# Turned one-hots of the attention's first pass, compared directly from spread rows of the step table

## The chip, the cores and the metric

The kernel runs on one core of one Trainium2 chip. The metric is the device time of one execution in microseconds (us). An execution has five engines that run their own instruction streams and meet at semaphores: TensorE (PE, with its weight loads PEld), VectorE (DVE), ScalarE (ACT), GpSimd (POOL) and SyncE (SP), which here only issues DMAs.

## The reference, cut to what matters

Four graph layers run one after the other over 3125 nodes and 53125 edges sorted by destination. The second layer is an attention over the edges:

```
scores = sum over d of q[row] * k[col] / sqrt(16)      # 8 heads, 16 features each
smax   = segment_max(scores, col);  exp = exp(scores - smax[col])
ssum   = segment_sum(exp, col);     alpha = exp / (ssum[col] + 1e-8)
out    = segment_sum(v[row] * alpha, col)
```

The change is in the first pass of this layer, which makes the scores. `q` and `v` of an edge's source node are fetched from memory by index. `k` of its destination node is picked from the chip's own memory by a product with a one-hot matrix.

## The kernel before, in words

The edges are handled in 440 steps of 128 edges; all edges of a step go to one window of 128 destination nodes. Column s of the table `dloc` (line 1028) holds, for the 128 edges of step s on the 128 partitions, the place of the destination in its window. Four steps are a group (U = 4), ten groups a body (UNROLL = 10), and eleven bodies the whole, so a pass has 110 groups, numbered 0 to 109. Buffers go round in a ring of five groups (RING = 5), and I call five groups a half body. `over_bodies` (line 369) writes the first and the last body out and loops over the nine between.

The first pass (`attend`, one function on each engine) does this for group g:

- POOL issues four indirect gathers (line 671), one per step, of the `q` and `v` rows of 128 source nodes, into one of five slots of `gath`. In every fifth group from the second body on, one of the four is left out, and its rows are picked by TensorE instead (`select_nodes` on DVE, line 1236, makes a wide one-hot, `pick_nodes` on PE, line 2016, does 25 products of it spread over four groups, ACT copies the result, line 1649). For that SP fetches a row of `pick_src` (line 556). A gather into a slot waits until the slot's old group is multiplied (`a_prod`) and parked.
- SP stores the `v` part of each gathered group to memory (`park`, line 560).
- DVE makes the one-hots of group g+1 (`make_onehot`, line 800): for each of the four steps one compare of the row 0..127 with one column of `dloc`. Edges lie on partitions, nodes along the row.
- PE turns these four one-hots (`turn`, line 1991, by the helper at line 1749), and ACT copies the result from PSUM into `onehotT` (line 1636), so that nodes lie on partitions.
- PE multiplies `onehotT` with the window's `k` (line 2031), which gives `k` of each edge. DVE multiplies this with the gathered `q` (line 1253) and sums over features (line 1256).

After the last group DVE makes `key` from `dloc` (line 1282) and adds it to the scores (line 1286), PE turns them (line 1881), and DVE scans them (line 1291) for the segments' maxima. POOL, once its last gather of the pass is issued, goes on with two large additions of bias rows (lines 743 and 744) that are needed much later; they wait for nothing of this pass.

Before the pass, in 152 rounds (`ROUNDS`), PE sums adjacency one-hots while small pieces of work are put between (`beside_round` on DVE, PE and ACT): the step tables near round 26, the rows for later picks (`spread_rows`, `rows_evacuated`) near rounds 27 and 28, a first normalisation from round 30 on. SP stores the sums of each round (line 537) into memory out of three staging buffers, and stores `edge_src` and `pick_src` at round 30.

Each engine takes its instructions strictly in the order in which its function is written; nothing reorders them.

## Time and profile before

| | |
|---|---|
| three runs | 2099.79, 2100.21, 2100.69 us; median 2100.21 |
| the profiled execution | 2100.49 us, its span 2098.9 us, mean granted TensorE clock 0.892 |
| busy share of the span | PE 78%, PEld 70%, DVE 69%, POOL 42%, ACT 25% |
| DMA | 259.14 MB, mean 123 GB/s |
| the first pass | from the first gather at 516.62 us to the `key` operation at 1078.87 us |

The span runs from the first to the last instruction; the execution's own time is 1.59 us longer. A busy share is an average over stages with different limits, so what follows goes by stretches of the span. The page's 40 slices are 52.5 us each.

### The profile page before, as it was taken

The numbers are of one execution on the slowest core, as the hardware profiler recorded it, in microseconds if no ns is written. First come the engines' busy times: TensorE is split into PE (matmuls) and PEld (weight loads), VectorE is DVE, ScalarE is ACT, GpSimd is POOL, SyncE is SP. The second block draws the span as 40 slices with busy tenths as digits, with TensorE's granted clock in tenths as the row PEclk, the third lists the DMA queues.
The fourth block names the chain that finished last, engine by engine and source line by source line (L and its number), as shares of the span: only waits on it lengthen the run. The fifth ranks groups of instructions, "written<-read, shape, count | busy, mean of one in ns | idle before, by whom it ended". The sixth has DMA issues, their size and how long they took to land.

```text
span 2098.9 us, 40566 instructions
## 1 busy us (share of the span) xinstructions
PE 1646.9 (78%) x11849; PEld 1479.2 (70%) x11850; DVE 1445.9 (69%) x2965; ACT 532.7 (25%) x1085; POOL 882.8 (42%) x890
## 2 busy tenths in 40 slices
PE   4554799996577788877844868859988988899886
PEld 2333688885466777777734867559988888888885
DVE  5755688857566655566579887487767777667774
ACT  1234333334211111111102676530011111111112
POOL 1000000001777777777722640100007777777773
PEclk9855799998789999999976998879999999999998
DMA  3112455532555555555521775004434444434442
GB/s 86 63 52 79 161 166 171 170 113 71 150 152 166 163 163 162 157 165 165 161 64 41 228 206 154 1 1 126 142 110 122 120 118 120 115 111 120 116 116 70
DMA packets 291216, 259.14 MB, mean 123 GB/s; under 512 B 34039, under 2 KB 270358, under 8 KB 290854
## 3 DMA queue, kind: packets, MB, share of 16 engines
q1 hardware_dynamic: 256742, 173.57, 27.3%
q0 software_dynamic: 34368, 84.21, 14.7%
q8 instruction: 60, 0.98, 0.2%
q14 instruction: 46, 0.38, 0.1%
HBM read 187.46 MB, written 70.19 MB: 123 GB/s over the span
## 4 chain that ended last, share of the span: by engine, by line
PE 54%; DVE 15%; issue 13%; POOL 12%; ACT 3%; DMA 2%; DVEq 0%; POOLq 0%; SPq 0%; ACTq 0%
POOL gath L671 11%; PE ps L2016 11%; PE ps L1925 6%; PE ps L1947 6%; PE ps L2127 5%; PE ps L1868 5%; PE ps L2031 4%; PE ps L1749 4%; PE ps L2138 3%; DVE onehot L1071 2%; DVE onehot L800 1%; DVE scratch L1291 1%; DMA gath<-h_rows,idx_stage 1%; PE ps L2153 1%; PE ps L2106 1%
## 5 line engine op out<-in xcount | busy, mean ns | idle before, releaser
L671 POOL DMA_INDIRECT gath<-qv_rows,idx_stage x420 | 405.4, 965 | 635.9 <-DMA qv_rows<-qkv 508.3
L671 POOL DMA_INDIRECT gath<-h_rows,idx_stage x385 | 377.2, 980 | 341.2 <-DMA h_rows<-h 224.2
L2138 PE MATMUL ps<-h,scratch 128*128 128x128 f32 x2750 | 328.4, 281 | 4.3 <-DVE scratch L1490 3.8
L2138 PEld LDWEIGHTS ps<-h,scratch 128*128 128x128 f32 x2750 | 324.2, 198 | 5.4 <-DVE scratch L1490 4.8
L800 DVE TENSOR_SCALAR onehot<-iota_node,dloc 128x128 f32<-128x128 f32 x1124 | 261.9, 311 | 16.6 <-PE ps L1868 14.9
L2016 PE MATMUL ps<-qkv,scratch 128*128 128x256 f32 x1000 | 255.4, 411 | 0.0
L1490 DVE TENSOR_TENSOR scratch<-score,ps 128x3200 f32<-128x3200 f32 x55 | 191.7, 3487 | 91.5 <-PE ps L2153 88.1
L2016 PEld LDWEIGHTS ps<-qkv,scratch 128*128 128x128 f32 x1000 | 204.4, 212 | 29.0
L1253 DVE TENSOR_TENSOR hT<-ps,gath 128x512 f32<-128x512 f32 x110 | 75.8, 689 | 190.1 <-PE ps L2031 174.0
L1613 ACT ACTIVATE qkv<-ps 128x800 uint16 x152 | 127.2, 837 | 267.1 <-PE ps L1947 267.1
L1636 ACT ACTIVATE hT<-ps 128x512 f32<-128x512 f32 x111 | 66.3, 597 | 416.5 <-PE ps L1749 416.5
L1071 DVE TENSOR_TENSOR onehot<-iota,score 128x1024 f16<-128x1024 f16 (+1 forms) x254 | 151.4, 637 | 26.5 <-PE ps L1947 24.6
L1749 PE MATMUL ps<-ident,onehot 128*128 128x128 f32 x444 | 79.3, 308 | 115.0 <-DVE onehot L800 114.9
L2153 PE MATMUL ps<-onehot,gath 128*128 128x128 f32 x880 | 125.3, 293 | 55.2 <-DVE onehot L800 35.1
L1731 ACT ACTIVATE gath<-gath 128x512 f32<-128x512 f32 x110 | 68.9, 630 | 390.5 <-DVE gath L1514 390.1
L1925 PE MATMUL ps<-h,qkv 128*128 128x129 f32 x1250 | 161.9, 281 | 0.1
L1947 PE MATMUL ps<-onehot 128*128 128x100 f16 x816 | 109.7, 236 | 64.7 <-DVE onehot L1071 40.6
L2153 PEld LDWEIGHTS ps<-onehot,gath 128*128 128x128 f32 x880 | 110.7, 201 | 63.9 <-issue 62.6
L1925 PEld LDWEIGHTS ps<-h,qkv 128*128 128x128 f32 x1250 | 148.7, 193 | 0.5 <-DVE qkv L475 0.3
L2127 PE MATMUL ps<-scratch,qkv 128*128 128x128 f32 x1250 | 142.2, 277 | 6.8 <-DVE qkv L475 6.3
L2127 PEld LDWEIGHTS ps<-scratch,qkv 128*128 128x128 f32 x1250 | 141.4, 194 | 7.5 <-DVE qkv L475 6.9
L1947 PEld LDWEIGHTS ps<-onehot 128*128 128x128 f16 x816 | 78.6, 102 | 96.4 <-issue 75.8
(312 smaller groups left out, 2263.9 us busy)
## 6 DMA issues: line engine op xcount, KB each, us to landing
gath<-sums_rows SPq DMA_DIRECT2D x200, 200.0 KB, 2.8
sums_rows<-qkv SPq DMA_DIRECT2D x152, 200.0 KB, 1.9
v_park<-gath SPq DMA_DIRECT2D x110, 256.0 KB, 3.3
gath<-v_park SPq DMA_DIRECT2D x110, 256.0 KB, 3.3
gath<-in_edge_attr SPq DMA_DIRECT2D x440, 64.0 KB
gath<-qv_rows,idx_stage POOLq DMA_INDIRECT x420
gath<-h_rows,idx_stage POOLq DMA_INDIRECT x385
score<-edge_src SPq DMA_DIRECT2D x55, 64.0 KB, 2.9
```

The source lines that it names most:

```text
L671: pool.indirect_dma_start(gath[:, i, 0:width], None, table[:, :], bass.IndirectOffsetOnAxis(ap=idx_stage[:, j // RING, i:i + 1], axis=0)). ...
L800: i = v.tensor_scalar(dst[:, u * P:(u + 1) * P], numbers[:, :], dloc[:, bass.DynSlice(g_expr * U + u, 1)], None, ALU.is_equal)
L1071: return v.tensor_tensor(dst.rearrange("p (u j k) -> p u j k", u=PER, k=2), iota16[:, 0:n].rearrange("p (j k) -> p j k", k=2).unsqueeze(1) ...
L1490: v.tensor_tensor(sel_home[home].rearrange("p (b e) -> p b e", b=NW), row.unsqueeze(1).to_broadcast([P, NW, P]), node_of_ps.unsqueeze(2).t ...
L1613: a.activation(stage_u16[r % STAGES_U].rearrange("p (k c) -> p k c", k=2), ps[:, bass.DynSlice(at, 2 * BANK)].rearrange("p (k c) -> p k c" ...
L1749: return pe.matmul(dst, src, ident[0:src.shape[0], 0:src.shape[0]], start=True, stop=True, is_transpose=True, **kw)
L1925: i = pe.matmul(ps[:, at:at + D + 1], adj[w % 2][:, b * P:(b + 1) * P], h_one[:, b, :], start=b == 0, stop=b == NW - 1)
L1947: i = pe.matmul(ps[:, bass.DynSlice(at, GW)], lanes16[r % PAIRS][:, u * P:(u + 1) * P], places16[r % PAIRS][:, u * GW:(u + 1) * GW], start ...
L2016: i = pe.matmul(ps[:, at:at + 2 * D], pick_home[place][:, b * P:(b + 1) * P], qkv3[:, b, 0:2 * D], start=b == 0, stop=b == NW - 1)
L2127: i = pe.matmul(ps[:, w * P:(w + 1) * P], adj[w % 2][:, b * P:(b + 1) * P], w3(bufA)[:, b, :], start=b == 0, stop=b == NW - 1)
L2138: i = pe.matmul(ps[:, B7:B7 + D], sel_home[home][:, b * P:(b + 1) * P], h[:, b, :], start=b == 0, stop=b == NW - 1)
L2153: i = pe.matmul(acc[:, bass.DynSlice(at[u], P)], gath[:, j % RING * U + u, D:2 * D], onehot[:, j % RING, u * P:(u + 1) * P], start=False, ...
```

## The change

The one-hot that PE needs has nodes on partitions: entry (n, e) is 1 where edge e goes to node n. The change compares it in this form. For that the table `dloc` is turned once, early: PE turns its four blocks of 128 columns (`turn_steps`, after round 29), DVE clamps the result to -1..128 and writes it as f16 (`rows_of_steps`, after round 32), and SP stores it to the new memory tensor `dst_rows` (after round 34) and waits for that. In the pass, SP fetches for every group one row of 512 f16 numbers spread over all 128 partitions (`spread_rows_of`, 128 KB written to the chip's memory), four groups ahead: groups 0 to 3 before the `qv_rows` stores, group g+4 at the head of `park` of group g, once the compare of group g-1 is done. DVE then makes `onehotT` of a group with one compare of this row with the partition's own number (`turned_onehot`). PE's `turn` and ACT's `turn` of every group are gone, and so are DVE's four compares of a group. The later passes keep `make_onehot`.

```diff
+        dst_rows = nc.dram_tensor("dst_rows", [4 * P, P], F16, kind="Internal").ap()
...
+        dst_stage = score[:, 2 * FS:2 * FS + 2 * P].bitcast(F16)
+        dst_spread = [onehot[:, j, 0:U * P // 2].bitcast(F16) for j in range(RING)]
...
+                if r == AFTER_TABLES + 14:
+                    sp.wait_ge(sem("params_ready"), 7)
+                    sp.dma_start(dst_rows.rearrange("(c s) e -> s c e", s=P), dst_stage.rearrange("s (c e) -> s c e", e=P)).then_inc(sem("table_stored"), 16)
+                    sp.wait_ge(sem("table_stored"), 48)
...
+            by_group = dst_rows.rearrange("(g u) e -> g (u e)", u=U)
+
+            def spread_rows_of(g, slot):
+                sp.dma_start(dst_spread[slot], by_group[bass.DynSlice(g, 1), :].rearrange("a e -> (a e)").partition_broadcast(P)).then_inc(sem(f"ring_in{slot}"), 16)
+            sp.wait_ge(sem("selected"), ROUNDS)
+            for g in range(RING - 1):
+                spread_rows_of(g, g)
             store_rows(qv_rows, qkv3, sem("qv_out"), 0, 2 * D)
...
             def park(k, j, first, last):
+                if not (last and j + RING - 1 >= UNROLL):
+                    if not (first and j == 0):
+                        hold(sp, sem("a_onehotT"), k * UNROLL + j, "sp")
+                    spread_rows_of(k * UNROLL + j + RING - 1, (j + RING - 1) % RING)
...
+            def rows_of_steps():
+                v.wait_ge(sem("steps_by_tensor"), 7)
+                v.tensor_scalar(dst_stage, ps[:, B7:B7 + 4 * P], -1.0, float(P), ALU.max, ALU.min).then_inc(sem("params_ready"), 1)
...
-            make_onehot(onehot[:, 0, :], 0, sem("a_onehot"))
+            def turned_onehot(g, slot, k, first):
+                hold(v, sem(f"ring_in{slot}"), (k * (UNROLL // RING) + first) * 16, "v")
+                v.tensor_scalar(onehotT[:, g, :], dst_spread[slot], lane[:, 0:1], None, ALU.is_equal).then_inc(sem("a_onehotT"), 1)
+
+            turned_onehot(0, 0, 0, 1)
...
-                if not (first and j < RING - 1):
-                    hold(v, sem("a_turned"), g + 2 - RING, "v")
-                make_onehot(onehot[:, (j + 1) % RING, :], g + 1, sem("a_onehot"))
+                if not (last and j == UNROLL - 1):
+                    if not (first and j == 0):
+                        v.wait_ge(sem("a_k"), g)
+                    turned_onehot((j + 1) % 2, (j + 1) % RING, k, (j + 1) // RING + 1)
...
-            def turn(g, sl):
-
-                a.wait_ge(sem("a_turned"), g + 1)
-                a.activation(onehotT[:, sl, :], ps[:, sl * BANK:(sl + 1) * BANK], ACT.Copy).then_inc(sem("a_onehotT"), 1)
...
-                turn(k * UNROLL + j + 1, (j + 1) % 2)
...
+            def turn_steps():
+                pe.wait_ge(sem("params_ready"), 6)
+                for c in range(4):
+                    i = pe.matmul(ps[:, B7 + c * P:B7 + (c + 1) * P], dloc[:, c * P:(c + 1) * P], ident[:, :], start=True, stop=True)
+                i.then_inc(sem("steps_by_tensor"), 1)
...
-                turn(g + 1, (j + 1) % 2, (j + 1) % RING)
```

How TensorE's row changes, in the loop over the middle bodies, between two pieces of a pick (`hT` holds `onehotT`, `scratch` the wide one-hot of the pick; the instructions named ISA only set addresses). Before:

```order
L2016 MATMUL ps<-qkv,scratch 128x256 x6
L1746 ISA
L2031 ISA
L2031 MATMUL ps<-qkv,hT 128x128
L2031 ISA
L2031 MATMUL ps<-qkv,hT 128x128
L2031 ISA
L2031 MATMUL ps<-qkv,hT 128x128
L2031 ISA
L2031 MATMUL ps<-qkv,hT 128x128
L1749 MATMUL ps<-ident,onehot 128x128 x4
L2016 MATMUL ps<-qkv,scratch 128x256 x6
```

The same place in the changed kernel (lines are shifted by the change):

```order
L2044 MATMUL ps<-qkv,scratch 128x256 x6
L1774 ISA
L2059 ISA
L2059 MATMUL ps<-qkv,hT 128x128
L2059 ISA
L2059 MATMUL ps<-qkv,hT 128x128
L2059 ISA
L2059 MATMUL ps<-qkv,hT 128x128
L2059 ISA
L2059 MATMUL ps<-qkv,hT 128x128
L2044 MATMUL ps<-qkv,scratch 128x256 x6
```

The four turns between the products of `k` and the next piece of the pick are gone; the pick's products now follow at once.

VectorE's row at the end of the pass, its last three groups and what follows. Before:

```order
L800 TENSOR_SCALAR onehot<-iota_node,dloc 128x128 x4
L1253 TENSOR_TENSOR hT<-ps,gath 128x512
L1256 TENSOR_REDUCE score<-hT 128x32
L800 TENSOR_SCALAR onehot<-iota_node,dloc 128x128 x4
L1253 TENSOR_TENSOR hT<-ps,gath 128x512
L1256 TENSOR_REDUCE score<-hT 128x32
L1282 TENSOR_SCALAR key<-dloc 128x448
L1286 TENSOR_TENSOR scratch<-score,key 128x512 x7
```

The same place in the changed kernel (the compare reads the spread rows, which lie in the tile `onehot`, and writes `onehotT`, in `hT`):

```order
L1264 TENSOR_SCALAR hT<-onehot,lane 128x512
L1289 TENSOR_TENSOR hT<-ps,gath 128x512
L1292 TENSOR_REDUCE score<-hT 128x32
L1289 TENSOR_TENSOR hT<-ps,gath 128x512
L1292 TENSOR_REDUCE score<-hT 128x32
L1318 TENSOR_SCALAR key<-dloc 128x448
L1322 TENSOR_TENSOR scratch<-score,key 128x512 x7
```

One compare of 512 columns stands where four of 128 stood, and the last group has none ahead of it (before, a group past the last was compared too).

SyncE's row at the head of the last body, before, is ten stores in a row:

```order
L560 DMA v_park<-gath 512x1x128 x10
L574 DMA gath<-v_park 128x4x128 x10
```

In the changed kernel each of the first six has the fetch of the spread row of the group four further on ahead of it:

```order
L565 DMA onehot<-dst_rows 128x512
L585 DMA v_park<-gath 512x1x128
L565 DMA onehot<-dst_rows 128x512
L585 DMA v_park<-gath 512x1x128
...
L565 DMA onehot<-dst_rows 128x512
L585 DMA v_park<-gath 512x1x128 x5
L599 DMA gath<-v_park 128x4x128 x10
```

So SP's queue now carries two transfers for each group, the fetch first and then the store.

## Rows read from the trace of the kernel before

**Rows 1.** Gathers, 600 to 1040 us: min/median/max ns; idle before: us, times
```profile
L671 POOL DMA_INDIRECT gath<-qv_rows,idx_stage x352: 942/946/1047, 600.0 to 1040.0; - x176
  issue: 98.4, 323
```

**Rows 2.** Timeline of POOL: start us, length us, what [idle before it <-releaser]
```profile
621.38 0.94 POOL L671 DMA_INDIRECT gath<-qv_rows,idx_stage  x1 [0.30 <-issue]
...
1002.32 0.95 POOL L671 DMA_INDIRECT gath<-qv_rows,idx_stage  x1 [0.30 <-issue]
```

**Rows 3.** Timeline of all engines, one half body near 800 us
```profile
791.61 0.94 POOL L671 DMA_INDIRECT gath<-qv_rows,idx_stage  x1 [0.30 <-issue]
798.86 3.48 DVE L1236 TENSOR_TENSOR scratch<-pick_row,ps 128x3200 f32<-128x3200 f32 x1
802.25 0.87 DVE L800 TENSOR_SCALAR onehot<-iota_node,dloc 128x128 f32<-128x128 f32 x4
803.18 1.12 PE L1749 MATMUL ps<-ident,onehot 128*128 128x128 f32 x4 [3.62 <-DVE onehot L800]
```

**Rows 4.** Chain of waits in order of time (start us, us, what), 480 to 1110 us
```profile
804.30 3.69 PE ps L2016 x12
...
828.18 3.70 PE ps L2016 x12
833.21 2.59 PE ps L2016 x12
...
1070.56 0.44 PE ps L1749 x4
```

**Rows 5.** Timeline of the pass's first body (group 6) and of group 55
```profile
553.08 1.02 POOL L671 DMA_INDIRECT gath<-qv_rows,idx_stage  x1 [0.30 <-issue]
556.11 0.69 DVE L1253 TENSOR_TENSOR hT<-ps,gath 128x512 f32<-128x512 f32 x1 [2.84 <-issue]
809.00 0.69 DVE L1253 TENSOR_TENSOR hT<-ps,gath 128x512 f32<-128x512 f32 x1 [3.56 <-PE ps L2031]
```

**Rows 6.** Timeline of the pass's end
```profile
1049.34 13.76 DVE L800 TENSOR_SCALAR onehot<-iota_node,dloc 128x128 f32<-128x128 f32 x1
1049.70 6.44 POOL L743 TENSOR_TENSOR h<-h,rows 128x3200 f32<-128x3200 f32 x1
1056.08 6.93 POOL L744 TENSOR_TENSOR x<-x,rows 128x3200 f32<-128x3200 f32 x1
1077.43 0.69 DVE L1253 TENSOR_TENSOR hT<-ps,gath 128x512 f32<-128x512 f32 x1
1078.87 0.38 DVE L1282 TENSOR_SCALAR key<-dloc 128x448 f32<-128x448 f32 x1
```

**Rows 7.** Timeline where VectorE and the gathers meet
```profile
569.23 3.88 DVE L1061 TENSOR_TENSOR keep<-scratch 128x3583 bf16<-128x3583 f32 x1
569.46 4.47 POOL L671 DMA_INDIRECT gath<-qv_rows,idx_stage  x1 [0.30 <-issue]
...
591.50 1.08 DVE L1228 TENSOR_SCALAR hT<-keep 128x3586 bf16<-128x3586 bf16 x1
591.75 1.65 POOL L671 DMA_INDIRECT gath<-qv_rows,idx_stage  x1 [0.30 <-issue]
...
603.79 1.01 POOL L671 DMA_INDIRECT gath<-qv_rows,idx_stage  x1 [0.30 <-issue]
...
1026.19 0.96 POOL L671 DMA_INDIRECT gath<-qv_rows,idx_stage  x1 [0.30 <-issue]
```

**Rows 8.** Timeline of the rounds, round 30 on TensorE
```profile
141.17 1.15 PE L1947 MATMUL ps<-onehot 128*128 128x100 f16 x8 [1.26 <-ACT qkv L1613]
```

**Rows 9.** Timeline of TensorE at the lower clock: eight and twelve records
```profile
528.54 2.07 PE L2031 MATMUL ps<-qkv,hT 128*128 x8 [1.21 <-ACT hT L1636]
1064.65 5.02 PE L2016 MATMUL ps<-qkv,scratch 128*128 128x256 f32 x12
```

**Rows 10.** The page's DMA issues: KB each, us from issue to landing
```profile
score<-edge_src SPq DMA_DIRECT2D x55, 64.0 KB, 2.9
```

More of the change, by code:

```diff
@@ L208, in gnn_kernel @@
         iota_node = sb("iota_node", [P, P])
-        dloc = sb("dloc", [P, NSP])
+        dloc = sb("dloc", [P, 4 * P])
         key = sb("key", [P, NSP])
@@ L262, in gnn_kernel @@
         B6 = 6 * BANK
+        dst_stage = score[:, 2 * FS:2 * FS + 2 * P].bitcast(F16)
+        assert 2 * FS + 2 * P <= NS * HEADS and NS <= 4 * P
+        dst_spread = [onehot[:, j, 0:U * P // 2].bitcast(F16) for j in range(RING)]
         gath_u16 = gath[:, :, :].rearrange("p a b -> p (a b)").bitcast(U16)
@@ L411, in slot_uses, with before_values @@
             return k * (UNROLL // RING) + j // RING + 1
+        ROWS_IN = (NG // RING) * 16
+        def before_values(j):
+            return ROWS_IN if j < RING else 0
         def value_in(j):
@@ L729, in _ @@
             pool.wait_ge(sem("step_tables"), 4)
-            pool.wait_ge(sem("table_stored"), 7 * 16)
+            pool.wait_ge(sem("table_stored"), 8 * 16)
             gather(0, qv_rows, 2 * D, sem("a_prod"), parked=True)
@@ L756, in _ @@
             pool.tensor_tensor(w3(bufA), w3(bufA), rows[:, 3:4, :].to_broadcast([P, NW, D]), ALU.add).then_inc(sem("x1_bf2"), 1)
-            pool.wait_ge(sem("table_stored"), 12 * 16)
+            pool.wait_ge(sem("table_stored"), 13 * 16)
             gather(1, h3_rows, D, sem("e_added"))
@@ L824, in _ @@
             v.wait_ge(sem("consts"), CONSTS)
-            step(v.memset(dloc[:, NS:NSP], -1.0))
+            step(v.memset(dloc[:, NS:4 * P], -1.0))
             step(v.memset(key[:, NS:NSP], -2e6))
@@ L1101, in beside_round @@
                     rows_evacuated()
+                if r == AFTER_TABLES + 12:
+                    rows_of_steps()
                 for p in range(len(PARTS)):
@@ L1279, in bank_of @@
                 return a[:, b * BANK:(b + 1) * BANK].rearrange("p (t r e) -> p t r e", t=BT, e=HEADS)
-            step(v.tensor_scalar(key[:, :], dloc[:, :], -1e5, NONE, ALU.is_lt, ALU.mult))
+            step(v.tensor_scalar(key[:, :], dloc[:, 0:NSP], -1e5, NONE, ALU.is_lt, ALU.mult))
             settle()
@@ L1366, in weigh @@
                     make_onehot(onehot[:, j % RING, :], g, sem("c_onehot"))
-                hold(v, value_in(j), (k + 1) * 16, "v")
+                hold(v, value_in(j), before_values(j) + (k + 1) * 16, "v")
                 v.tensor_tensor(values[j].rearrange("p u (e d) -> p u e d", d=HD),
@@ L1512, in add_edges @@
                 v.wait_ge(sem(f"gathered{j % RING}"), edges_gathered(k, j))
-                v.wait_ge(sem(f"ring_in{j % RING}"), BODIES * 16 + slot_uses(k, j) * 16 * U)
+                v.wait_ge(sem(f"ring_in{j % RING}"), ROWS_IN + BODIES * 16 + slot_uses(k, j) * 16 * U)
                 v.tensor_tensor(ring[j % RING], ring[j % RING], gath_lo[j % RING], ALU.add).then_inc(sem("e_added"), 1)
@@ L1631, in _ @@
                 a.activation(*qkv_move(NW + w), ACT.Copy).then_inc(sem("k_out"), 1)
-            def turn(g, sl):
-                a.wait_ge(sem("a_turned"), g + 1)
-                a.activation(onehotT[:, sl, :], ps[:, sl * BANK:(sl + 1) * BANK], ACT.Copy).then_inc(sem("a_onehotT"), 1)
-            turn(0, 0)
             def attend(k, j, first, last):
@@ L1916, in beside_round @@
                     spread_rows()
+                if r == AFTER_TABLES + 9:
+                    turn_steps()
             def multiply_blocks(w, blocks):
@@ L1986, in _ @@
                 project(i_)
-            def turn(g, sl, j):
-                pe.wait_ge(sem("a_onehot"), g + 1)
-                for u in range(U):
-                    i = transpose(ps[:, sl * BANK + u * P:sl * BANK + (u + 1) * P], onehot[:, j, u * P:(u + 1) * P])
-                i.then_inc(sem("a_turned"), 1)
             def count_segments():
@@ L2003, in _ @@
             pe.wait_ge(sem("k_out"), NW)
-            turn(0, 0, 0)
             PICK_BLOCKS = {RING - 1: range(0, 6), 0: range(6, 12), 1: range(12, 18), 2: range(18, NW)}
@@ L2045, in _ @@
             over_bodies(pe, attend)
-            pe.wait_ge(sem("a_onehotT"), NG + 1)
             for b in range(LB):
```

## The prediction, written before the changed kernel was run

> **What bounds the kernel now.** I read four views in this order. The page puts 54% of the chain that ended last on TensorE and only 11% on the gathers (line 671), which invites the reading that TensorE bounds the first pass and that taking work off it pays one to one. Second, the gathers by themselves [rows 1]: 352 of them between 600 and 1040 us, a median of 0.946 us each, and before nearly every one an idle time of 0.30 us that waits for nothing (98.4 us over 323 of them). So POOL never stops. Third, two points of POOL's timeline [rows 2]: the first gather of group 20 at 621.38 and that of group 100 at 1002.32 us are 16 half bodies apart, 380.94 / 16 = 23.81 us for a half body of 19 gathers. Fourth, the chain in order of time [rows 4]: the first piece of a pick starts at 804.30 and the next at 828.18 us, 23.88 us per half body. Two queues thus run at the same pace by coincidence, POOL alone and TensorE with DVE, and neither waits for the other. What ties them is only the lag: group 6's product starts at 556.11, 2.0 us after the end of its last gather (553.08 + 1.02 = 554.10), which is about what the data need to land [rows 5], while group 55's last gather starts at 791.61 and ends at 792.55 [rows 3] and its product starts at 809.00 [rows 5], 16.5 us later. About 14 us of that lag is not needed.
>
> The lag is paid at the end of the pass [rows 6]. POOL is through with its last gather and starts its two bias additions at 1049.70; they end at 1056.08 + 6.93 = 1063.01. A compare of DVE (line 800, 0.22 us each in the x4 row of rows 3: 0.87 / 4) that starts at 1049.34 lasts 13.76 us, to 1063.10. DVE was shut out for both additions, with four groups still to do, and `key` starts at 1078.87. From there to the scans nothing of this pass runs beside.
>
> **The change, part by part.**
>
> *TensorE and ACT in the pass.* Per group the turns go: 0.44 us of the chain [rows 4]. In four of the five groups of a half body that is 4 x 0.44 = 1.8 us. In the fifth, DVE's wide one-hot ends at 798.86 + 3.48 = 802.34 and the pick starts only at 804.30, because four compares and the turns stand ahead of it [rows 3, 4]; now the pick needs the wide one-hot alone: 1.96 us. The chain's half body becomes 23.88 - 3.7 = 20.2 us against POOL's 23.81. So the lag of 14 us melts at 3.6 us per half body and is gone after four of the 19 half bodies left. From then on the pass runs at POOL's pace, which nothing that goes away touches. ACT's copies (line 1636) were waited for only through this same chain, so they count for nothing of their own.
>
> *The pass's end.* The last group's product can start about 2.0 us after the last gather ends at 1049.7, so near 1051.7; `key` follows the start of the last product by 1078.87 - 1077.43 = 1.44 us [rows 6], so DVE reaches it near 1053.1. The compare for the last group stands before the product of group 108, near 1044.5, so POOL's additions do not meet it. But `key` is the same kind of operation as the compare that was shut out [rows 6], so I let it wait until 1063.05, and after it line 1286. Gain: 1078.87 - 1063.05 = 15.8 us. What is late next is POOL's second addition. The bounds: 0, if the lag is kept, and 1078.87 - 1053.1 = 25.8 us, if `key` and line 1286 are not shut out.
>
> *DVE's compare.* Four of 0.22 us go, one of 512 columns comes. Line 1282 does 448 columns in 0.38 us [rows 6], against 0.22 for 128: 0.165 us for 320 columns, so 512 take about 0.42 us; above, 0.69 us as the product of 512 columns [rows 5]. The gain of 0.45 us per group lies beside POOL's pace: nothing. But the new compare meets the gathers. A DVE operation of 3.88 us stretched a gather to 4.47, and one of 1.08 us (line 1228, one source, as the new compare) stretched one to 1.65 [rows 7]. Both gathers end 0.82 us after the DVE operation does (573.93 and 573.11; 593.40 and 592.58), where a free one takes 0.946 [rows 1]: so there seems to be a moment, 0.12 us into a gather, that it cannot pass while such an operation runs. Beside the short compares the longest gather was 1.047 [rows 1]; 22 of the 352 were over 0.955 us, the first and the last of them in rows 7, by 0.06 on average, together 1.2 us. That fits if a compare of 128 columns shuts POOL out for about 0.1 us only. The new one would for about 0.3 us. If the two meet by chance, each costs 0.3 x 0.3 / (2 x 1.25) = 0.036 us, 110 of them 4.0 us; less the 1.5 us of the old: +2.5. It adds to the pass directly, as POOL is its pace. The bounds: -1.5, if they never meet, and 110 x 0.3 = 33 us, if each meets. For the second speaks that with no lag left DVE's compare stands at a fixed place behind a landing, so they may meet always or never.
>
> The Trainium skill ("SBUF — State Buffer", section "Who interferes with whom") says that a single-source DVE operation in a two-port mode holds the port pair it shares with GpSimd for its whole length and the other blocks fully. The trace agrees for the long one (1.08 us; gather 1.65 us). By that rule each compare would hold 0.42 us, which by chance meetings is 110 x 0.42 x 0.42 / 2.5 = 7.8 us, an estimate from the page's rule and the durations above, in place of 4.0.
>
> *SP.* `park` of a group gets a fetch ahead of it (128 KB) and a wait for the compare of the group before. Behind that wait are the store of `v` and, through it, the gather five groups on. The wait cannot bind: that gather also waits for the product of the group parked, which comes two groups later than the compare. A fetch of half the size lands in 2.9 us [rows 10]; this one is issued four groups, 4 x 23.81 / 5 = 19 us, ahead of its use. Nothing, bounds 0 and two such landings at the pass's start, 5.8 us. The 110 x 128 KB = 14 MB more of traffic meet a POOL whose pace is its own issue, so I take nothing for them.
>
> *The rounds.* `turn_steps` is eight records of 128 columns on PE, 2.07 us at the low clock that TensorE has there, as in rows 9. PE stands idle for 1.26 us after the round before [rows 8], so 0.8 remain. `rows_of_steps` is one operation over 512 columns from PSUM, as the product is, 0.69 [rows 5]. Together +1.5, bounds 0 and 2.8 us. SP's wait for its store of `dst_rows` (about 3 us, by rows 10) lies behind three staging buffers, one for each round of at least 1.15 + 1.26 = 2.4 us [rows 8]. The four early fetches stand ahead of `qv_rows`' stores, which wait for later work: nothing.
>
> *The sum*, on the profiled execution: 2100.49 - 15.8 + 2.5 + 1.5 = 2088.7 us; the median of the three runs is 0.3 below the profiled one, so 2088.4. I forecast **2088.5 us**, 0.56% faster.
>
> **The rivals.**
>
> *A. The compare holds up a gather in every group (slower).* Place: the compare falls on a gather's early moment. Price: up to 110 x 0.3 = 33 us, which gives 2100.5 - 15.8 + 1.5 + 33 = 2119 us. It decides from (15.8 - 1.5) / 110 = 0.13 us per group. For it: rows 7, and that the phase is fixed once the lag is gone. My reckoning of the phase: the compare comes some 1.5 us after the product's start (as `key` does), so 0.95 + 2.0 + 1.5 = 4.45 us after the last gather's start, which is 0.7 us into a period of 1.25; it ends at 1.1, and the next gather's moment is at 1.37. A landing 0.3 us later and they meet. Against it: the short compares cost 1.2 us in all, and the miss by 0.3 us. Chance 0.17.
>
> *B. TensorE's clock.* TensorE gets idle time in each group once the lag is gone. After its idle 3.62 us [rows 3] it ran twelve pick records in 3.69 us instead of 2.59 [rows 4], at the lower of the two clock levels for a part; a whole piece at 1.2 GHz took 5.02 [rows 9]. If it stayed there, a half body would be 20.2 + 4 x 2.4 + 5 x 1.0 = 34.8 us (2.07 for eight records is twice the higher level's time), above POOL's pace; being busy all the time lifts the clock again, so the chain would settle near POOL's pace with the lag kept. Then the end stays as it is: 2100.5 + 1.5 + 1 = 2103, or anywhere up to it. Against it: in the half body as it is, with an idle stretch of 3.62 us in it, all later pieces take 2.59. Chance 0.10.
>
> *C. The lag is gone only in part (not all that it says).* A compare of group 107 or 108 is still shut out at 1049.70, and up to three groups of 2 to 4 us follow 1063.1: 2092 to 2099 us. Chance 0.10.
>
> *D. `key` gets in.* It starts between the additions or ahead of them: up to 25.8 us in place of 15.8, 2079 us. Against it: the 13.76 us of rows 6 span the border at 1056.1. Chance 0.10.
>
> **How the numbers follow.** The forecast has 0.53, with a range of its own from 2085 to 2094 (the compare's meetings 0 to 5 us, the rounds 0 to 2.8). The rivals have 0.17, 0.10, 0.10 and 0.10. A measurement tells about 0.2%, 4.2 us, from no change. Faster than 2096.0: 0.53 + 0.10 (D) + 0.06 (C) = 0.69 and 0.02 of A: 0.71. Within 0.2%: 0.04 of C, 0.06 of B, 0.03 of A: 0.13. Slower: 0.12 of A, 0.04 of B: 0.16. The range for 8 in 10 goes from 2079, D's end, to 2105, which holds B and leaves out most of A.
>
> **What would show it.** Right: a product that starts about 2 us behind its last gather from about the fourth body on; TensorE idle in the pass (its busy time in the pass less by the turns); gathers still 1.25 us apart and the last near 1049 to 1054; the additions right behind; `key` or its predecessor with a length of about 9 us ending with line 744. Wrong: gathers with a median above 1.0 us or regular ones of 1.2 (A); pick pieces of 4 to 5 us everywhere (B); a compare of 10 us or more at the end (C); `key` near 1054 (D).

## The result, and the profile after

The changed kernel takes 2086.64 us (median of 6 runs, 2084.96 to 2092.77) beside 2102.64 us of the kernel before: a ratio of 0.9933, with a 95% interval of 0.9918 to 0.9948, which is 0.67% faster. In a second comparison (e8 below) the ratio was 0.9934. The profiled execution has a span of 2085.8 us at a mean granted clock of 0.884, against 2098.9 and 0.892.

In the changed kernel the names move down the file: gathers 671 to 696, the product 1253 to 1289, the wide one-hot 1236 to 1271, `key` 1282 to 1318, its addition 1286 to 1322, the scan 1291 to 1327, the additions 743 and 744 to 768 and 769, the picks 2016 to 2044, the turning of the scores 1881 to 1909. The compare is line 1264.

The row of groups from 600 to 1040 us (columns: busy time and mean of one | idle time before and what ended most of it):

```profile
L696 POOL DMA_INDIRECT gath<-qv_rows,idx_stage x350 | 334.0, 954 | 106.6 <-issue 95.7 <-DMA v_park<-gath 7.6 <-DVE hT L1289 3.3
L2044 PE MATMUL ps<-qkv,scratch 128*128 128x256 f32 x914 | 256.6, 440 | 108.1 <-DVE scratch L1271 108.1
L1289 DVE TENSOR_TENSOR hT<-ps,gath 128x512 f32<-128x512 f32 x93 | 64.1, 689 | 189.3 <-PE ps L2059 117.3 <-DMA gath<-qv_rows,idx_stage 71.9
L1264 DVE TENSOR_SCALAR hT<-onehot,lane 128x512 f32<-128x512 f16 x92 | 45.6, 496 | 0.2
```

The gathers go on as before, one per 1.25 us with 0.30 us of issue between them [rows 1]. New is what the others wait for: TensorE stands idle 108 us ahead of picks, and 71.9 us of the product's waits end with the gathered rows. The same stretch as a whole, before and then changed (columns: length, busy time of each engine and count, then granted clock, DMA share and GB/s):

```profile
600.00:1040.00 440.00, 358.17 (x2032) 320.70 (x2030) 262.88 (x571) 64.84 (x129) 333.07 (x352) 0.93 0.58 162
```
```profile
600.00:1040.00 440.00, 330.76 (x1653) 290.36 (x1652) 228.15 (x296) 11.17 (x38) 333.69 (x350) 0.86 0.72 190
```

TensorE, DVE and ACT lost 27, 35 and 54 us of work; the stretch is no shorter for it, since GpSimd has the same 333 us. Near 800 us the timeline shows the lag as it now is:

```profile
797.22 0.95 POOL L696 DMA_INDIRECT gath<-qv_rows,idx_stage  x1 [0.30 <-issue]
798.47 0.94 POOL L696 DMA_INDIRECT gath<-qv_rows,idx_stage  x1 [0.30 <-issue]
...
800.85 2.75 PE L2044 MATMUL ps<-qkv,scratch 128*128 128x256 f32 x12
...
808.50 0.95 POOL L696 DMA_INDIRECT gath<-qv_rows,idx_stage  x1 [0.30 <-issue]
...
813.02 0.69 DVE L1289 TENSOR_TENSOR hT<-ps,gath 128x512 f32<-128x512 f32 x1 [2.98 <-DMA gath<-qv_rows,idx_stage]
...
814.56 3.48 DVE L1271 TENSOR_TENSOR scratch<-pick_row,ps 128x3200 f32<-128x3200 f32 x1
...
818.17 5.48 PE L2044 MATMUL ps<-qkv,scratch 128*128 128x256 f32 x12 [5.38 <-DVE scratch L1271]
```

The gather at 808.50 is group 58's last; it ends at 809.45 and the product follows at 813.02, 3.6 us later, where it was 16.5 us for group 55 [rows 3, 5]. The last row matters below: the first twelve records of a pick now take 5.48 us, after 5.38 us in which TensorE was idle, while twelve later ones (800.85) take 2.75. Before, the first twelve took 3.69 us [rows 4].

The end of the pass, from the timeline:

```profile
1051.03 0.69 DVE L1289 TENSOR_TENSOR hT<-ps,gath 128x512 f32<-128x512 f32 x1 [2.15 <-DMA gath<-qv_rows,idx_stage]
...
1052.77 6.42 POOL L768 TENSOR_TENSOR h<-h,rows 128x3200 f32<-128x3200 f32 x1
1055.61 0.69 DVE L1289 TENSOR_TENSOR hT<-ps,gath 128x512 f32<-128x512 f32 x1 [3.06 <-DMA gath<-qv_rows,idx_stage]
...
1057.06 9.27 DVE L1318 TENSOR_SCALAR key<-dloc 128x448 f32<-128x448 f32 x1
1059.14 6.92 POOL L769 TENSOR_TENSOR x<-x,rows 128x3200 f32<-128x3200 f32 x1
1066.36 4.30 DVE L1322 TENSOR_TENSOR scratch<-score,key 128x512 f32<-128x512 f32 x7
1067.11 9.37 PE L1909 MATMUL ps<-ident,scratch 128*128 128x128 f32 x56 [15.48 <-DVE scratch L1322]
1076.52 7.62 DVE L1327 TENSOR_TENSOR_SCAN scratch<-hT,ps 128x3584 f32<-128x3584 bf16 x1 [5.86 <-PE ps L1909]
```

No operation of a group is shut out: the last product and its sum run beside the first addition. But `key`, 0.38 us long in [rows 6], lasts 9.27 us and ends 0.27 us behind the second addition: it is shut out now in place of the compare. And the turning that follows takes 9.37 us.

### The profile page after: what moved, and what is told of

It is laid out like the page before. It is cut to its first block, busy times and chain, and to the rows that moved or that the text cites. A ratio compares the mean times of both kernels' runs of the same rounds, so it can differ in the third digit from the quotient of the medians.

```text
span 2085.8 us, 39217 instructions
## 1 busy us (share of the span) xinstructions
PE 1597.5 (77%) x11413; PEld 1430.6 (69%) x11414; DVE 1398.7 (67%) x2632; ACT 466.5 (22%) x974; POOL 882.6 (42%) x890
## 4 chain that ended last, share of the span: by engine, by line
PE 19%; POOL 11%; DVE 9%; issue 9%; DMA 2%; ACT 1%; POOLq 0%; DVEq 0%; ACTq 0%
POOL gath L696 11%; PE ps L2153 6%; PE ps L1896 5%; PE ps L2164 2%; DMA gath<-h_rows,idx_stage 2%; DVE scratch L1327 1%; PE ps L1909 1%; PE ps L2132 1%; PE ps L2125 1%; PE ps L2179 1%; DVE stat L803 1%; DVE gath L1550 1%; DVE qkv L485 1%; DVE key L1318 0%; PE ps L2116 0%
## 5 line engine op out<-in xcount | busy, mean ns | idle before, releaser
L696 POOL DMA_INDIRECT gath<-h_rows,idx_stage x385 | 372.1, 967 | 342.4 <-DMA h_rows<-h 225.3
L2044 PE MATMUL ps<-qkv,scratch 128*128 128x256 f32 x1000 | 278.9, 438 | 109.9 <-DVE scratch L1271 109.9
L2164 PE MATMUL ps<-h,scratch 128*128 128x128 f32 x2750 | 318.8, 276 | 4.3 <-DVE scratch L1526 3.9
L2164 PEld LDWEIGHTS ps<-h,scratch 128*128 128x128 f32 x2750 | 313.7, 193 | 5.4 <-DVE scratch L1526 4.8
L2044 PEld LDWEIGHTS ps<-qkv,scratch 128*128 128x128 f32 x1000 | 215.2, 222 | 147.4 <-issue 106.8
L825 DVE TENSOR_SCALAR onehot<-iota_node,dloc 128x128 f32<-128x128 f32 x680 | 150.3, 302 | 20.7 <-PE ps L1896 18.3
L2179 PEld LDWEIGHTS ps<-onehot,gath 128*128 128x128 f32 x880 | 106.4, 194 | 72.7 <-issue 72.0
L2059 PEld LDWEIGHTS ps<-qkv,hT 128*128 128x128 f32 x880 | 118.8, 202 | 35.4 <-issue 29.5
L2059 PE MATMUL ps<-qkv,hT 128*128 x880 | 119.6, 285 | 27.2 <-DVE hT L1264 27.1
```

Of the source, the lines that this page charges most:

```text
L696: pool.indirect_dma_start(gath[:, i, 0:width], None, table[:, :], bass.IndirectOffsetOnAxis(ap=idx_stage[:, j // RING, i:i + 1], axis=0)). ...
L825: i = v.tensor_scalar(dst[:, u * P:(u + 1) * P], numbers[:, :], dloc[:, bass.DynSlice(g_expr * U + u, 1)], None, ALU.is_equal)
L2044: i = pe.matmul(ps[:, at:at + 2 * D], pick_home[place][:, b * P:(b + 1) * P], qkv3[:, b, 0:2 * D], start=b == 0, stop=b == NW - 1)
L2059: i = pe.matmul(ps[:, k_at + u * D:k_at + (u + 1) * D], onehotT[:, sl, u * P:(u + 1) * P], qkv[:, bass.DynSlice(at[u] * 3 + 2 * D, D)], st ...
L2164: i = pe.matmul(ps[:, B7:B7 + D], sel_home[home][:, b * P:(b + 1) * P], h[:, b, :], start=b == 0, stop=b == NW - 1)
L2179: i = pe.matmul(acc[:, bass.DynSlice(at[u], P)], gath[:, j % RING * U + u, D:2 * D], onehot[:, j % RING, u * P:(u + 1) * P], start=False, ...
```

## The experiments

Twelve kernels ran. Of the theories: **T1**, the gain is paid at the pass's end, where the lag's groups and GpSimd's additions both delayed `key`, and GpSimd sets the pace of the pass; **T2**, TensorE's clock falls when it idles more, and this takes back a part. The rivals to T1 are that the removed work itself is what counts, and that the compare costs the gathers dearly.

**e1, e2, e9, e10: the additions held back.** One line in `pool`'s program, ahead of the two additions, makes them wait until the seven pieces of the addition of `key` (line 1286) are through, in the kernel before (e1) and in the changed one (e2):

```diff
+            pool.wait_ge(sem("l_copied"), LB)
```

> The kernel before with one wait more: POOL starts its two bias additions only when line 1286 is through. Nothing else is changed; the turns stay. Theory (the lag was paid because the additions shut DVE out): DVE's compare at the pass's end lasts 0.3 us and not 13.76, key starts near 1078.9 - 13.5 = 1065.4 us, and the time falls by 11 to 14 us without the change. Rival (TensorE's work in the pass is what the change saved): the lag and the turns are as before, so at most the few us of the additions move and the time stays within 4 us of the kernel before. Second rival (the additions only move the shut-out into the scans): key early, but the scans or the copies after it are stretched by up to 13 us, no gain.

> The changed kernel with the same wait. Theory: key lasts 0.38 us in place of 9.27, starts at 1057.1 us and line 1322 follows at once; the additions run beside the turning and the first scan, which read one operand from PSUM. 9 us less than the changed kernel, up to 12 if TensorE's shorter idle time before the turning (6 us for 15.5) leaves it more of the higher clock level. Rival (POOL's additions are on the path themselves, for by_node behind them): no gain. Against the first run this tells what the change is worth once the shut-out is gone: the theory says the lag alone, 1065.4 - 1057.1 = 8 us.

(The added line moves the numbers behind it by one.) e1 measured 2088.67 us, a ratio of 0.9922 (0.9905 to 0.9938): nothing of the change is in it, and in this measurement it gains as much. e2 measured 2080.38 us, 0.9874 (0.9851 to 0.9898). To have all four corners against the same runs of before, they ran once more on one chip:

> The changed kernel itself, beside the next two on one chip, so that the four corners (before or changed; additions where they stand or held back) are compared by the same runs of before. Expected 12 to 17 us under before (ratio 0.992 to 0.994). Theory (the two edits remove the same stall, the shut-out of the key's arithmetic, each in its own way, and the change removes besides the lag of TensorE behind the gathers): changed alone and held back alone are within 3 us of each other.

> Before with GpSimd's additions held until the logits are copied. Theory: 10 to 17 us under before, as the key no longer stands behind the additions, though the lag stays. Rival (e1's gain was a matter of the chip it ran on): under 7 us.

> The changed kernel with the additions held back. Theory (lag and shut-out are two stalls, and with both gone the gain is that of the lag, 10.8 us in e2's trace against e1's at the scan, on top of held back alone, less what the parts behind give back): 5 to 11 us under e9 and 6 to 12 us under e8, near 0.987 to 0.990 of before. Rival (e2 was a favourable measurement, and the second edit brings nothing beside the first): within 3 us of e8 and e9.

| | additions where they stand | additions held back |
|---|---|---|
| turns as before | 2102.6 us | 2090.01 us, 0.9946 (0.9928 to 0.9964) |
| one-hots compared turned | 2086.43 us, 0.9934 (0.9916 to 0.9953) | 2077.45 us, 0.9886 (0.9867 to 0.9906) |

Changed alone is 16.2 us under before, held back alone 12.6, both 25.2. The two add up nearly (28.8). Two of the expected sizes were missed: changed alone and held back alone lie 3.6 us apart, not within 3, and e10 is 12.6 us under e9, not 5 to 11. The timelines of e1 and of e2 say what each removes, e1 first:

```profile
1066.32 0.87 DVE L801 TENSOR_SCALAR onehot<-iota_node,dloc 128x128 f32<-128x128 f32 x4
...
1068.69 0.38 DVE L1283 TENSOR_SCALAR key<-dloc 128x448 f32<-128x448 f32 x1
...
1069.94 8.12 PE L1882 MATMUL ps<-ident,scratch 128*128 128x128 f32 x56 [2.05 <-DVE scratch L1287]
```
```profile
1053.53 0.69 DVE L1290 TENSOR_TENSOR hT<-ps,gath 128x512 f32<-128x512 f32 x1 [2.73 <-DMA gath<-qv_rows,idx_stage]
...
1054.98 0.38 DVE L1319 TENSOR_SCALAR key<-dloc 128x448 f32<-128x448 f32 x1
...
1056.14 8.59 PE L1910 MATMUL ps<-ident,scratch 128*128 128x128 f32 x56 [6.35 <-DVE scratch L1323]
...
1059.86 6.43 POOL L769 TENSOR_TENSOR h<-h,rows 128x3200 f32<-128x3200 f32 x1 [8.86 <-DVE scratch L1323]
```

In e1 no operation is shut out (four compares in 0.87 us), and `key` waits for the lagging groups alone. In e2 neither is left: `key` starts 1.45 us behind the last product. Two stalls thus stood in a row at the pass's end, the lag and the shut-out, and the change removes the first and the part of the second that hit a compare. The stretch from the end of the last gather to the first piece of the addition of `key` shows the same in every corner: 29.6 us before, 14.9 in e1 and in e9, 13.6 in the changed kernel and in e8, 4.4 and 4.5 in e2 and e10. Against before that is 14.7, 16.0 and 25 us less, beside 12.6, 16.2 and 25.2 in the times of the table. e10, at 2077.45 us, is the fastest kernel that ran.

**e4, e5: TensorE kept busy before the turning.** In the changed kernel (15) and in e2's (6), behind the last group on `pe`:

```diff
+            for i_ in range(15):
+                pe.matmul(ps[:, 0:BANK], ident[:, :], Wt[:, 0:4, :].rearrange("p a b -> p (a b)"), start=True, stop=True)
```

> The changed kernel with 15 idle products of 128 by 512 behind the pass's last group on TensorE, about 0.87 us each at the higher clock level (two records of twice the 216 ns that a record of 256 columns takes), so 13 us of the 15.5 that TensorE is idle there. Theory (the turning behind the pass, 56 records in 9.37 us against 6.49 before, is slow because TensorE was idle for 15.5 us): it takes 6.5 us again and the time falls by 3 us. Rival (it is slow because it waits for line 1322's pieces, which come every 0.6 us): it stays above 8 us and the time does not change; if the products run at the lower level they end too late and cost up to 10 us.

> The changed kernel with GpSimd's bias additions held until the logits are copied (as in e2) and 6 idle 128x512 multiplications on TensorE behind the last group's products (as e4's 15, at 0.87 us each: 5.2 us of the 6.35 us that TensorE was idle there in e2). Theory (the turning and the masked sums behind the key run at TensorE's lower clock because it was idle before): the turning at line 1910's place takes about 6.6 us in place of e2's 8.59, the scan comes 2 us earlier than in e2 (near 1062.8), and the time is 2 to 3 us under e2's, near 2078. Rival (TensorE's clock there only falls a little later, so that what is kept in the turning is lost in the products or the second pass behind it): the turning is quick, but the time is e2's 2080 within 1 us. Rival (the idle multiplications are still running when the key is done): the turning begins later than 1056.1 and nothing is gained.

The turning as the timeline of e4 has it, and the granted clock over it (third number from the end of the last row; then the same row of the kernel before and of the changed one):

```profile
1050.80 13.04 PE L2074 MATMUL ps<-Wt,ident 128*128 128x512 f32 x30
...
1073.03 7.62 DVE L1327 TENSOR_TENSOR_SCAN scratch<-hT,ps 128x3584 f32<-128x3584 bf16 x1 [3.00 <-PE ps L1909]
...
1066.40:1073.00 6.60, 6.52 (x56) 6.33 (x56) 3.63 (x7) 0.00 (x0) 0.00 (x0) 1.00 0.27 81
```
```profile
1080.10:1086.60 6.50, 6.48 (x56) 6.32 (x56) 3.48 (x6) 0.02 (x1) 0.00 (x0) 1.00 1.04 303
```
```profile
1067.10:1076.50 9.40, 9.37 (x56) 9.18 (x56) 3.56 (x6) 0.00 (x0) 0.00 (x0) 0.68 0.13 38
```

So T2 holds for the turning: 56 records take 6.48 us at a clock of 1.00 (before; 6.52 in e4) and 9.37 at 0.68 (changed, after 15.48 us idle). The total shows little of it: e4 2086.52 us (0.9909, 0.9889 to 0.9929), which is 0.1 us under the changed kernel by medians and 5 by the ratios; e5 2081.12 us (0.9899, 0.9882 to 0.9915) against e2's 0.9874, so no gain. In e5's trace the turning is quick too: from its `key` to the scan 7.72 us pass, where e2's took 9.79. Two microseconds of this kind are below what these runs can tell.

**e3, e11, e12: turns put back as idle work.** In the changed kernel TensorE does, behind each group's products, four turns that nobody reads:

```diff
+                for u in range(U):
+                    transpose(ps[:, (j + 1) % 2 * BANK + u * P:(j + 1) % 2 * BANK + (u + 1) * P], ident[:, :])
```

> The changed kernel with four turns of the unit matrix put back behind every group's products of k on TensorE, into the two unused banks; nobody waits for them. Theory (POOL paces the pass): the chain of TensorE and DVE needs 20.2 + 5 x 0.44 = 22.4 us and something at the pick for a half body against 23.8 of the gathers, so the lag still melts, only more slowly; the last gather stays near 1051.8, and the time is that of the changed kernel within 2 us; it may be up to 3 us less if the busier TensorE keeps the higher clock level for the turning behind the pass. Rival (TensorE's work bounds the pass): 110 x 0.44 = 48 us more work, and most of the gain of 14 us is gone.

It measured 2088.66 us (0.9925, 0.9909 to 0.9941), within a few us of the changed kernel, although TensorE was busy for 375 us from 600 to 1040 us in place of 331. So it is not the removed work itself that counts. The lag did not come back whole and did not go either: it stood at 10.7 us in group 20 and at 10.6 in group 105 (last gather of group 105 at 1033.18, its product at 1044.70). At the end a compare met the additions:

```profile
1033.18 0.95 POOL L696 DMA_INDIRECT gath<-qv_rows,idx_stage  x1 [0.30 <-issue]
...
1044.70 0.69 DVE L1289 TENSOR_TENSOR hT<-ps,gath 128x512 f32<-128x512 f32 x1 [4.52 <-PE ps L2059]
...
1053.98 12.65 DVE L1264 TENSOR_SCALAR hT<-onehot,lane 128x512 f32<-128x512 f16 x1
...
1068.98 0.69 DVE L1289 TENSOR_TENSOR hT<-ps,gath 128x512 f32<-128x512 f32 x1 [0.93 <-PE ps L2059]
```

Behind this shut-out two groups were left to do, where it was four before, and the stretch from the end of the last gather to the addition of `key` is 17.8 us, between the 13.6 of the changed kernel and the 29.6 of before.

By the prediction's arithmetic e3's half body is 20.2 + 5 x 0.44 = 22.4 us, less than GpSimd's 23.8, so the lag should melt. It does not, because the piece of the pick after the wide one-hot takes 5.48 us, as in the changed kernel; all 19 of them between 600 and 1040 us took over 4.5. The 22.4 us hold this piece at the 3.69 us of [rows 4], so with 5.48 the sum is 24.2 us. From one wide one-hot to the next the timeline has 23.89 us:

```profile
819.43 3.48 DVE L1271 TENSOR_TENSOR scratch<-pick_row,ps 128x3200 f32<-128x3200 f32 x1
...
843.32 3.48 DVE L1271 TENSOR_TENSOR scratch<-pick_row,ps 128x3200 f32<-128x3200 f32 x1
```

The gathers of this trace need 23.9 us for a half body too (16 of them from group 20 to group 100), so the lag stays. This is the prediction's rival B at work, in a smaller form. The test is to take TensorE's idle time away there. In `pick_nodes`, ahead of the wait for the wide one-hot, three idle multiplications in e3's kernel (e11) and five in the changed one (e12):

```diff
+                    for i_ in range(3):
+                        pe.matmul(ps[:, 0:BANK], ident[:, :], Wt[:, 0:4, :].rearrange("p a b -> p (a b)"), start=True, stop=True)
                     pe.wait_ge(sem("selectors_made"), ROUNDS + n + 1)
```

> The kernel of e3 (the changed kernel with four idle turns for each group) and, ahead of TensorE's wait for each wide one-hot, 3 idle 128x512 multiplications (0.87 us each, 2.6 of the 3.42 us that it was idle there). Theory (e3's lag stayed at 10.5 us because the first twelve records of each pick ran at the lower clock after that idle time, 5.48 us in place of 2.75, which makes a half body of 22.4 us longer than the gathers' 23.8): with the piece at about 2.75 us the lag melts over the bodies to 3 to 6 us, the compare at the end is no longer shut out, and the last product starts by 1058, not at 1068.98. Rival (e3's lag has another cause, the turns themselves being on the chain at their full cost): the pieces are at 2.75 and the lag still stays at 9 to 11 us.

> The changed kernel with 5 idle 128x512 multiplications (4.35 us) ahead of TensorE's wait for each wide one-hot, where it was idle for 5.4 us. Theory (the slow pick pieces are what keeps the product of the group behind a pick 6.4 us behind its last gather): the pieces take about 2.75 us in place of 5.48, the lag of that group falls to about 3.7 us, and the end of the pass and the time stay where they were within 2 us, since GpSimd sets the pace. Rival (idle multiplications delay the pick, because the wait was shorter than they are): pieces of 2.75 us with the lag unchanged or longer.

e11's timeline:

```profile
815.16 2.74 PE L2040 MATMUL ps<-Wt,ident 128*128 128x512 f32 x6
...
818.75 2.85 PE L2046 MATMUL ps<-qkv,scratch 128*128 128x256 f32 x12 [0.84 <-DVE scratch L1271]
...
1033.59 0.94 POOL L696 DMA_INDIRECT gath<-qv_rows,idx_stage  x1 [0.30 <-issue]
...
1038.38 0.69 DVE L1289 TENSOR_TENSOR hT<-ps,gath 128x512 f32<-128x512 f32 x1 [1.71 <-PE ps L2061]
...
1056.04 0.69 DVE L1289 TENSOR_TENSOR hT<-ps,gath 128x512 f32<-128x512 f32 x1 [2.90 <-DMA gath<-qv_rows,idx_stage]
...
1057.49 9.39 DVE L1318 TENSOR_SCALAR key<-dloc 128x448 f32<-128x448 f32 x1
```

With more work on TensorE than e3 the piece falls to 2.85 us (in 11 of the 19 half bodies, in the others it stays at 4.2 to 5.5), the lag of group 105 from 10.6 to 3.9 us, and the last product comes 12.9 us earlier. So e3's lag was the clock's. Why the clock stays low for so long in e3 is open. The idle time ahead of the piece is 3.42 us there, no longer than the 3.62 us of [rows 3], but the granted clock is 0.50, the lower level, from 822.0 to 828.5 us in e3, and in the kernel before only from 827.0 to 830.0 around its pick. In time e11 has 2087.66 us (0.9931, 0.9914 to 0.9948), only 1 us under e3. Of those 12.9 us `key`'s shut-out takes back most: line 1322 starts at 1066.92 in place of 1070.85, and the turning behind it takes 9.38 us in place of 7.86, after a longer idle time. e12 was a half miss: 2090.12 us (0.9935, 0.9913 to 0.9956). The piece after the wide one-hot took 2.85 us in 6 of the 19 half bodies only and about 4.5 in the others, ahead of which 2.0 to 3.7 us of idle time were left. The lag of the group behind was 6.1 us in group 60 and 3.7 in group 105 (6.4 and 6.1 in the changed kernel), and the time did not fall.

**e6: each compare twice.**

```diff
+                v.tensor_scalar(hT[:, (3 + g) * U * P:(4 + g) * U * P], dst_spread[slot], lane[:, 0:1], None, ALU.is_equal)
                 v.tensor_scalar(onehotT[:, g, :], dst_spread[slot], lane[:, 0:1], None, ALU.is_equal).then_inc(sem("a_onehotT"), 1)
```

> The changed kernel with each of the 110 comparisons done twice, the first time into unused columns; each is 0.48 us of VectorE with one scalar and no second tensor. Theory (a comparison holds up the gather that it falls beside by a small part of its own length, so that the first 110 cost 2.3 us over the pass): the last gather begins 2 to 4 us later than the changed kernel's 1051.81 and the time is 2 to 4 us longer. Rival (the 2.3 us by which the last gather came later than by the sum have another cause, such as the transfers of the spread rows): the last gather begins within 0.7 us of 1051.81, since only VectorE, which has slack in each group, does more. Rival (each comparison holds up GpSimd for its whole length): the last gather begins 20 us or more later, 110 x 0.48 us being 53 us at most.

The columns were not unused: they hold the scans' mask, which the extra compares overwrite; instructions and waits are the same. It measured 2093.7 us (0.9957, 0.9945 to 0.997), some 5 to 7 us more. The row of the gathers, of e6 and of the changed kernel (first and last start in us):

```profile
L696 POOL DMA_INDIRECT gath<-qv_rows,idx_stage x420: 942/946/3491, 518.5 to 1058.9; - x140
```
```profile
L696 POOL DMA_INDIRECT gath<-qv_rows,idx_stage x420: 942/946/4669, 517.4 to 1051.8; - x140
```

Over the pass e6 takes 540.4 us, ten traces of kernels with a single compare took 533.3 to 535.4. So 110 further compares cost 5.0 to 7.1 us, 0.05 to 0.06 us each. Neither rival of that expectation holds: it is not nothing, and not the 0.48 us of their length. What one compare costs by itself does not follow directly, as the two stand back to back (801.23 and 801.62 us in e6's timeline, 0.48 us each). If they act as one block of twice the length, the prediction's formula, with its square, makes the pair four times as dear as one; by that estimate the first 110 cost a third of the further 110, 1.7 to 2.4 us.

**e7: small spread rows.** From the sixth fetch on only 32 of the 512 columns come, so that the one-hots, and with them the output, are wrong.

```diff
-                    spread_rows_of(k * UNROLL + j + RING - 1, (j + RING - 1) % RING)
+                    spread_rows_of(k * UNROLL + j + RING - 1, (j + RING - 1) % RING, U * P if first and j == 0 else 32)
```

> The changed kernel in which the fetches of the spread rows from the sixth on bring 32 of the 512 columns, so that the one-hots of the attention's first pass are wrong from then on while every instruction and wait stays. Theory (the fetches of 128 KB for each group are what lengthened the landing of the gathered rows from about 2.0 to 3.5 us): the product follows its last gather's end by 2.0 to 2.4 us instead of 2.9 to 6.6 in the later bodies, the share of the DMA engines from 600 to 1040 falls from 0.72 to about 0.58, and the pass's end comes 0.5 to 1 us earlier, with nearly the same time (0 to 2 us less). If the fetches also hold up the gathers themselves (GpSimd's descriptors wait for the queues), the last gather begins 1 to 3 us before 1051.81. Rival (the landing is longer because the product now follows directly, at whatever state the queues have, and the fetches have no part in it): the lag stays at 3 to 6 us and the last gather where it was.

```profile
600.00:1040.00 440.00, 334.35 (x1659) 293.62 (x1658) 228.68 (x295) 11.46 (x38) 333.46 (x350) 0.86 0.60 164
```

2087.23 us (0.993, 0.9911 to 0.9948), the changed kernel's time. The DMA share falls from 0.72 to 0.60 and the pass takes 535.0 us, so the 14 MB have no visible part in the gathers or in the time. They do have one in the landing. Among groups 20 to 104 the product's wait ended with the gathered rows in 24 groups of the changed kernel, on average 3.9 us behind the end of the last gather, and between 3.7 and 4.0 us in the eight other traces with full spread rows that have such waits. In e7 it did so in 15 groups, at 3.1 us. The product of group 58 comes at 3.4 us there (3.6 in the changed kernel), that of group 60, which waits for TensorE, at 6.1 (6.4). So the theory holds for the landing by some 0.7 us, not for the whole of it: why it is 3.1 us even then, where it was 2.0 for group 6 [rows 5], is open.

## Why the prediction came out right, and where a step missed

The time and its sign were right: 2088.5 us forecast, 2086.6 measured, 0.56% forecast and 0.67% measured. In part this closeness is luck: over six runs the kernel before takes 2102.6 us, 2.4 more than the median that the forecast started from, and the gain was 16.0 us where 11.7 were forecast. By its steps:

- *GpSimd is the pace, TensorE's work is off the path.* Right. TensorE's busy time fell by 27 us and the pass did not shorten.
- *The pass's end, -15.8 us.* Right in mechanism and size. From the end of the last gather to line 1286 / 1322 it was 1079.28 - 1049.70 = 29.6 us before ([rows 6] and the line below) and is 1066.36 - 1052.77 = 13.6 us: -16.0. `key` was shut out for 9.27 us, as described. The four corners confirm that the shut-out of `key` was still there to be had (another 9.0 us).

```profile
1079.28 4.30 DVE L1286 TENSOR_TENSOR scratch<-score,key 128x512 f32<-128x512 f32 x7
```

- *The chain's half body of 20.2 us, and rival B.* This step missed. The 20.2 us keep the first piece of a pick at its 3.69 us [rows 4]. It took 5.48 in the changed kernel, and of 19 such pieces between 600 and 1040 us 18 took over 4.5. The half body is thus about 20.2 + 1.8 = 22.0 us, under GpSimd's 23.8 by 1.8 instead of 3.6, and the product of group 60, the one behind a pick, still comes 6.4 us behind its last gather, where about 2 were expected. The forecast held by that rest: with four short turns more in each group (e3) the lag stays at 10.6. Against rival B the prediction said that in the half body as it was, with an idle stretch of 3.62 us [rows 3], all later pieces take 2.59. The later ones did so afterwards too (2.75 in the timeline); it was the first one that grew. The longer idle time (5.38 us) is not the whole reason, as e3 has 5.48 us behind 3.42.
- *The compare, +2.5 us, and rival A.* Over-sized for the kernel as changed. First to last gather took 532.1, 535.5 and 535.2 us in the three traces with turns (before, e1, e9) and 533.3 to 535.4 with the compare: the difference is within what two traces of one kernel differ by. That compares hold up the gathers is shown by e6. The prediction had 0.036 us for each chance meeting. By the rule of the Trainium skill ("SBUF — State Buffer", section "Who interferes with whom"), with the hold over the whole length, the estimate was 7.8 / 110 = 0.07 us for the 0.42 us assumed, and it is 0.09 for the 0.48 us that the compare takes. e6's further compares cost 0.05 to 0.06 us each; if each pair acts as one block, a single compare costs 0.015 to 0.02, less than the prediction and the rule have. That the compares that went had cost 1.5 us is not shown, and neither is what the new ones cost beside them. Rival A's full meeting of each compare did not occur, in e6 either.
- *The rounds, +1.5 us.* Not seen. The first gather starts at 516.6, 517.8 and 518.4 us in the three traces of the old rounds, and between 515.9 and 518.6 in eleven of the new. What hides the two operations is not settled.
- *SP and DMA, 0.* Right for the time, by e7. The landing does get longer by some 0.7 us, with no visible part in the pass's length.
- *What the sum lacked:* the turning at the lower clock, 9.37 us for 6.49 in this trace, 8.32 in e8's: +1.8 to +2.9 us. With it, and without the two terms that were not seen, the sum is 2100.5 - 15.8 + 1.8 to 2.9 = 2086.5 to 2087.6 us. The profiled execution of the changed kernel took 2087.4 us, that of e8 2085.9. The misses had opposite signs, which is the other reason why the total was within 2 us.

Rival C did not come in the changed kernel: its last compare starts at 1048.40 and the first addition at 1052.77, 4.4 us apart. It came in e3, with 12.65 us. Of rival D it was right that `key` can be had about 10 us earlier, but only by moving the additions.

Behind the scans the traces differ by more than the change can explain. The edge pass's row, before and then changed:

```profile
L1490 DVE TENSOR_TENSOR scratch<-score,ps x55: 3480/3487/3489, 1575.9 to 2047.1; 128x3200 f32<-128x3200 f32 x55
```
```profile
L1526 DVE TENSOR_TENSOR scratch<-score,ps x55: 3480/3487/3489, 1568.0 to 2034.1; 128x3200 f32<-128x3200 f32 x55
```

That is 471.2 and 466.1 us for the same work; e1, e8 and e2 had 469.2, 467.6 and 472.9. One trace's 5 us here is the spread of executions, and the gain of 7.9 us at this pass's start in the changed trace (11.2 in e8's, which starts it at 1564.7) is only a part of the 16 us that the medians show. Where the rest lies between the two is not settled by single traces.

## What to carry to other kernels

When one engine paces a loop, work taken off another pays only where the lag it had is paid back, at the loop's end; look there for a second stall that stands behind the first, because removing one shows only a part, and moving two independent operations by one wait was worth nearly as much here (12.6 us) as removing 440 turns (16.2 us). An engine freed from work idles longer, and TensorE may then do the piece behind the idle time wholly at the lower clock (here 5.48 us in place of 3.69): work out the new half body with that piece at the lower clock before counting on the slack. Size a term of 1 to 3 us only from several traces of the same code.

## What the hardware showed that I had not expected

- More work made the pass's end earlier: with 57 idle multiplications more between 600 and 1040 us (114 records), e11's last product starts at 1056.04 and e3's at 1068.98, since 11 of the 19 pick pieces behind them take 2.85 us in place of 5.48.
- An operation of 0.38 us (`key`) takes 9.27 us beside GpSimd's two additions, and does not slip in between them: in e8 it lasted 10.02 us, in e6 10.09.
- Ahead of the turning, idle times of 14.6 to 17.8 us were followed by 8.1 to 9.4 us for 56 records, but 2.05 us by 6.49 before and by 8.12 in e1, 6.35 by 8.59 (e2), and 2.63 us behind e4's 13 us of dense work by 6.52. The picks show the same: 3.42 us of idle time were followed by a piece of 5.48 us in e3, 3.62 by one of 3.69 before. The idle time right before the piece does not tell its length by itself.
